# Context turned by DMA as 16-bit halves and joined on chip; values in banks of their own; small products reordered

## The edit

From the second batch on the context is no longer turned by TensorE. One transposing DMA (`turn_ctx`) reads 368 context rows from DRAM as 16-bit halves, 1024 a row, and leaves the low and high half of one number in neighbouring partitions. Four copying DMAs (`part_planes`) part them into two planes; GpSimd writes the low halves (`lower_halves`) and ScalarE the high halves (`upper_halves`) into the 32-bit words of `ctx_bits`, which lie in two of the former tiles of `kmap`; its other three hold the mapped keys, now of one batch at a time. High and low part are then made from `ctx_bits` in one instruction each. Values take the two banks that the transposes held, the transposes of x go to the ring of four, and `kv` stands ahead of the mapped keys, of which tile 2 follows the values of tile 0. The copying and subtracting engines follow that order. Cut to its core:

```diff
+            first_rows = ctx_nat[:, 1]
+            flat_nat = ctx_nat[:].rearrange("p a j d -> p (a j d)").bitcast(U16)
+            turned_ctx = flat_nat[:, 0:2 * KC * SKX].rearrange("p (k t) -> p k t", t=SKX)
+            planes = flat_nat[:, NT * H * 2:NT * H * 2 + 2 * KC * SKX].rearrange("p (w k t) -> p w k t", w=2, t=SKX)
+            ctx_bits = kmap[:].rearrange("p t f -> p (t f)")[:, 0:KC * SKX].rearrange("p (k t) -> p k t", t=SKX)
+            halves = ctx_bits.bitcast(U16).rearrange("p k (t w) -> p k t w", w=2)
...
 
-            def t_ring(last=False):
-                ring = [("x", 0, r) for r in range(GB)]
-                for r in range(GB):
-                    ring += [("ctx", r + 1, j) for j in range(NT) if not (last and r == GB - 1)]
-                return ring
-
-            T_RING = {"sum": t_ring(), "gv": t_ring(), "out": t_ring(), "last": t_ring(last=True)}
+            T_RING = []
+            for r in range(GB):
+                T_RING += [("wo", r, 0)] + [("v", r, j) for j in range(NT)]
 
...
             for r in range(GB):
-                M_RING += [("kt", r, c) for c in range(KC)] + [("kmap", r, i) for i in range(2 * HPC)]
-                M_RING += [("wo", r, 0)] + [("v", r, j) for j in range(NT)]
+                for c in range(KC):
+                    M_RING += ([("x", 0, c)] if r == 0 else []) + [("kt", r, c)]
+                M_RING += [("kmap", r, i) for i in range(2 * HPC)]
                 M_RING += [("qt", 0, c) for c in range(KC)] if r == 0 else []
                 M_RING += [("qmap", 0, p) for p in range(NP)] if r == 0 else []
-            assert not len(T_RING["sum"]) % 2 and not len(T_RING["gv"]) % 2 and not len(M_RING) % 4
...
                 def _(sp):
-                    def load_ctx(g, r):
-                        b = g * GB + r
-                        if not (isinstance(g, int) and g == 0 and r < 2):
-                            sp.wait_ge(ctx_t, (b - 1) * NT)
-                        dst, src = ctx_nat[:, r % 2], ctx_dram[b]
-                        full = NT - 1
-                        sp.dma_start(dst[:, 0:full, :], src[0:full * P, :].rearrange("(j p) d -> p j d", p=P)
-                                     ).then_inc(ctx_ld[r % 2], 16)
-                        sp.dma_start(dst[0:TT[-1][1], full, :], src[full * P:SK, :]).then_inc(ctx_ld[r % 2], 16)
+                    def turn_ctx(b):
+
+                        if b >= 2:
+                            sp.wait_ge(planes_ld, (b - 1) * 64)
+                        row = min(b * SK, B * SK - SKX)
+                        sp.dma_start(turned_ctx, ctx_rows[row:row + SKX, :], transpose=True).then_inc(ctx_turned, 16)
+
+                    def part_planes(b):
+
+                        sp.wait_ge(ctx_turned, b * 16)
+                        if b == 1:
+                            sp.wait_ge(ctx_t, NT)
+                        else:
+                            sp.wait_ge(upper_ok, b - 1)
+                            sp.wait_ge(lower_ok, b - 1)
+                        skip = b * SK - min(b * SK, B * SK - SKX)
+                        for w in range(2):
+                            for i in range(2):
+                                sp.dma_start(planes[i * P // 2:(i + 1) * P // 2, w, :, 0:SK],
+                                             turned_ctx[w:P:2, i:2 * KC:2, skip:skip + SK]).then_inc(planes_ld, 16)
 
...
                     sp.dma_start(bv_bc[:], a["L0_xattn_bv"].partition_broadcast(P)).then_inc(bv_ld, 16)
-                    load_ctx(0, 1)
                     sp.dma_start(gates[:, 0:1], a["g_xattn"].partition_broadcast(P)).then_inc(gates_ld, 16)
                     sp.dma_start(gates[:, 1:2], a["g_ffn"].partition_broadcast(P)).then_inc(gates_ld, 16)
+                    turn_ctx(1)
...
                         for r in range(GB):
+                            b = g * GB + r
+                            if b + 1 < B:
+                                part_planes(b + 1)
                             if r == 1 and mode != "last":
                                 load_x(g + 1)
                             load_w(g, mode, r)
-                            if r < 2:
-                                load_ctx(g, r + 2)
-                            elif mode != "last":
-                                load_ctx(g + 1, r - 2)
-                            b = g * GB + r
                             if b == 2:
                                 load_weight("o", wo_ld)
                             if b == B - 3:
...
                             if b >= 2:
                                 store_attn(b - 2)
+                            if b + 2 < B:
+                                turn_ctx(b + 2)
                             if b == B - 1:
                                 load_gate_value(1)
                             if mode != "sum":
...
+                            lower_halves(b + 1)
                         if b:
                             pool.wait_ge(kv_mm, b)
                         pool.tensor_copy(one_columns(), mask_of(b, NH)).then_inc(ones_ok, 1)
+
+                    def lower_halves(n):
+
+                        pool.wait_ge(planes_ld, n * 64)
+                        if n >= 2:
+                            pool.wait_ge(ctx_lo, NT + n - 1)
+                        pool.tensor_copy(halves[:, :, 0:SK, 0], planes[:, 0, :, 0:SK]).then_inc(lower_ok, 1)
 
                     def rstd(g):
...
+                    def upper_halves(n):
+
+                        act.wait_ge(planes_ld, n * 64)
+                        if n >= 2:
+                            act.wait_ge(ctx_lo, NT + n - 1)
+                        nc.scalar.activation(halves[:, :, 0:SK, 1], planes[:, 1, :, 0:SK], ACT.Copy).then_inc(upper_ok, 1)
+
+                    def hi_ctx(n):
+
+                        act.wait_ge(upper_ok, n)
+                        act.wait_ge(lower_ok, n)
+                        if n >= 2:
+                            act.wait_ge(v_mm, (n - 1) * NT)
+                        nc.scalar.activation(ctxT[n % 2][0][:, :, 0:SK], ctx_bits[:, :, 0:SK], ACT.Copy).then_inc(ctx_hi, 1)
 
...
                                         setup_weight("q", m, WV_DONE + m)
-                                    hi_ctx(g, mode, r + 1, j)
+                                upper_halves(1)
+                                hi_ctx(1)
                             else:
                                 if turns:
-                                    hi_ctx(g, mode, r + 1, 0)
+                                    upper_halves(b + 1)
+                                kv_copy(b - 1)
                                 for j in range(NT - 1):
                                     kmap_lower_out(b, j)
-                                if turns:
-                                    hi_ctx(g, mode, r + 1, 1)
-                                kv_copy(b - 1)
-                                kmap_lower_out(b, NT - 1)
                                 denominators(b - 1)
                                 if g == WO_GROUP:
                                     setup_weight("o", r, LATER_DONE + r)
+                                if turns:
+                                    hi_ctx(b + 1)
+                                kmap_lower_out(b, NT - 1)
                                 if mode == "sum":
-                                    magnitudes(g, r, range(SUM_PER_SLOT - 1))
+                                    magnitudes(g, r, range(SUM_PER_SLOT))
                                 else:
                                     ternary_bf16(g, r)
-                                if turns:
-                                    hi_ctx(g, mode, r + 1, 2)
-                                if mode == "sum":
-                                    magnitudes(g, r, range(SUM_PER_SLOT - 1, SUM_PER_SLOT))
...
                                                 hi.bitcast(F32), ALU.subtract).then_inc(ctx_lo, 1)
+
+                    def lo_ctx(n):
+
+                        dve.wait_ge(ctx_hi, NT + n)
+                        hi, lo = (t[:, :, 0:SK] for t in ctxT[n % 2])
+                        nc.vector.tensor_tensor(lo, ctx_bits[:, :, 0:SK], hi.bitcast(F32), ALU.subtract).then_inc(ctx_lo, 1)
...
                                         setup_weight("q", j - 1, WV_DONE + j - 1)
-                                        lo_ctx(g, mode, r + 1, j - 1)
-                                elif j == 1:
-                                    if g == WO_GROUP:
-                                        setup_weight("o", r, LATER_DONE + r)
-                                    if turns and t < 0:
-                                        lo_ctx(g, mode, r + 1, 2)
+                                elif j == 0 and g == WO_GROUP:
...
+                                    setup_weight("o", r, LATER_DONE + r)
                                 dve.wait_ge(v_mm, b * NT + j + 1)
                                 if j == 0:
                                     dve.wait_ge(bv_ok, b + 1)
```

(133 more changed lines are left out.)

47 lines of the change are left out of this document (18 added, 29 removed).

## The computation

```python
# per batch; x is normalized first, ctx is not
q = heads(layernorm(x), Wq, bq); k = heads(ctx, Wk, bk); v = heads(ctx, Wv, bv)
q_prime = relu(q @ Wqf.T)                     # 100 x 64 per head
k_prime = relu(k @ Wkf.T) * mask              # 361 x 64 per head
kv = k_prime.T @ v                            # 64 x 32 per head
out = (q_prime @ kv) / (q_prime @ sum(k_prime) + 1e-8)
x = x + tanh(g_xattn) * (out @ Wo.T + bo)
x = x + tanh(g_ffn) * ffn(layernorm(x))       # 8-bit activations, ternary weights 512 -> 4096, 2048 -> 512
```

## The kernel as it stood

| | |
|---|---|
| time, median of three | 1281.16 us |
| profiled execution: its time | 1278.35 us |
| profiled execution: its span | 1276.6 us |
| PE (TensorE matmul) busy | 1245.1 us, 98% |
| VectorE, ScalarE, GpSimd busy | 756.1, 551.0, 251.5 us |
| chain that ended last: TensorE, VectorE, DMA | 92%, 3%, 1% |
| matmul lines of keys and values in that chain | L1262 16%, L1263 15%, L1264 15% |
| span from 100 to 700 us | PE busy 600.0, DVE 317.7, ACT 249.2, POOL 72.4 us; granted clock 1.00; DMA share 0.31 |

### Profiler output for the unedited kernel

How to read it: one execution, slowest core, us unless ns; L and a number is a source line. 1 busy time by engine, 2 the same in 40 slices (tenths; PEclk the granted TensorE clock), 3 DMA queues, 4 the chain that set the end, 5 groups by cost and what they waited for, 6 DMA issues and landing times.

```text
span 1276.6 us, 29198 instructions
## 1 busy us (share of the span) xinstructions
PE 1245.1 (98%) x12580; PEld 982.1 (77%) x12580; DVE 756.1 (59%) x1327; ACT 551.0 (43%) x958; POOL 251.5 (20%) x208
## 2 busy tenths in 40 slices
PE   7999999999999999999999999999989999999977
PEld 6898989989898998989899898989745555555533
DVE  5255526535652663565266356526588888888863
ACT  4445444533434343343434344343435554545532
POOL 1011102001110200111020011103124444434421
PEclk9999999999999999999999999999999999999999
DMA  5234414332222323222232322353534344444413
GB/s 181 87 120 143 130 53 133 94 89 65 72 81 73 111 71 90 65 72 83 70 99 83 90 65 72 92 154 82 147 108 126 97 120 102 112 116 106 105 33 83
DMA packets 181034, 123.80 MB, mean 97 GB/s; under 512 B 121826, under 2 KB 146954, under 8 KB 180778
## 3 DMA queue, kind: packets, MB, share of 16 engines
q1 hardware_dynamic: 180682, 121.87, 35.0%
q10 hardware_dynamic: 224, 0.07, 0.0%
HBM read 79.83 MB, written 19.40 MB: 78 GB/s over the span
## 4 chain that ended last, share of the span: by engine, by line
PE 92%; DVE 3%; DMA 1%; issue 1%; POOL 1%; ACT 0%; SPq 0%; ACTq 0%; DVEq 0%; POOLq 0%
PE m_banks L1262 16%; PE m_banks L1264 15%; PE m_banks L1263 15%; PE m_banks L1522 8%; PE bank L1366 7%; PE m_banks L1408 7%; PE bank L1559 6%; PE bank L1522 4%; PE bank L1341 3%; PE m_banks L1495 2%; PE bank L1381 2%; PE bank L1262 2%; PE bank L1264 2%; PE bank L1263 2%; PE bank L1349 1%
## 5 line engine op out<-in xcount | busy, mean ns | idle before, releaser
L795 ACT ACTIVATE kT_qT<-m_banks,bias_col 128x361 f32<-128x361 f32 x128 | 71.8, 563 | 239.5 <-PE m_banks L1264 239.5
L1262 PE MATMUL m_banks<-ctxT_hi,wkT_hi 128*128 128x362 f32 x512 | 172.7, 337 | 0.2 <-issue 0.2
L1154 DVE SCALAR_TENSOR_TENSOR vones<-m_banks,maskT,bv_masked 128x512 f32<-128x512 f32 (+1 forms) x96 | 72.0, 750 | 164.6 <-PE m_banks L1264 162.8
L1263 PE MATMUL m_banks<-ctxT_lo,wkT_hi 128*128 128x362 f32 x512 | 168.7, 329 | 0.0
L1264 PE MATMUL m_banks<-ctxT_hi,wkT_lo 128*128 128x362 f32 x512 | 168.3, 329 | 0.0
L945 DVE TENSOR_TENSOR ctxT_lo<-bank,ctxT_hi 128x512 fp32r<-128x512 f32 (+1 forms) x95 | 62.7, 660 | 171.8 <-ACT ctxT_hi L690 171.6
L1262 PE MATMUL m_banks<-wvT_hi,ctxT_hi 128*128 128x512 f32 (+1 forms) x384 | 157.7, 411 | 0.0
L595 POOL TENSOR_TENSOR bv_masked<-bv_bc,maskT 128x1536 f32<-128x1536 f32 x32 | 89.8, 2807 | 329.3 <-DVE vones L1154 324.0
L1264 PE MATMUL m_banks<-wvT_hi,ctxT_lo 128*128 128x512 f32 (+1 forms) x384 | 151.2, 394 | 0.0
L1263 PE MATMUL m_banks<-wvT_lo,ctxT_hi 128*128 128x512 f32 (+1 forms) x384 | 150.8, 393 | 0.0
L1522 PE MATMUL m_banks<-wgvT,hT 128*128 128x512 bf16 x560 | 130.0, 382 | 7.1 <-DVE u L1066 7.1
(11 more groups left out here) (148 smaller groups left out, 2200.9 us busy)
## 6 DMA issues: line engine op xcount, KB each, us to landing
w_stage<-in_L_ffn_w_gv SPq DMA_DIRECT2D x32, 512.0 KB, 4.2
ctx_nat<-in_ctx SPq DMA_DIRECT2D x31, 512.0 KB, 5.1
w_stage<-in_L_ffn_w_out SPq DMA_DIRECT2D x16, 512.0 KB, 4.2
ctx_nat<-in_ctx SPq DMA_DIRECT2D x32, 210.0 KB, 5.4
attn_scratch<-attn_sb SPq DMA_DIRECT2D x32, 200.0 KB, 4.1
attn_in<-attn_scratch SPq DMA_DIRECT2D x25, 256.0 KB, 3.2
x_in<-in_x SPq DMA_DIRECT2D x25, 256.0 KB, 3.5
out_dram<-o_sb SPq DMA_DIRECT2D x25, 256.0 KB, 2.3
```

The costliest lines, as they stand in the source:

```text
L795: nc.scalar.activation(kT[:, c, :], m_bank(("kt", r, c))[:, 0:SK], ACT.Identity, bias=bias_col[:, 1, c:c + 1]).then_inc(kt_ok, 1)
L1154: nc.vector.scalar_tensor_tensor(value_columns(j, n), m_bank(("v", r, j))[0:n, :].rearrange("p (h e) -> p h e", e=HD), maskT[0:n, j, b:b + ...
L1262: nc.tensor.matmul(out_, lh, rh, start=(k == 0), stop=False)
L1263: nc.tensor.matmul(out_, lh, rl, start=False, stop=False)
```

## On the chip

Change in run time: +2.4%.

The changed kernel took 1311.89 us (median; 1310.16 to 1315.76) against 1281.02 us before, a ratio of 1.0237 with a 95% interval of 1.0207 to 1.0267: 31 us slower, where 35 us less was forecast.

The account below looks back on a forecast made before the run. The prediction took TensorE to bound the attention phase: 1281 us before, less 38 us for the context's transposes, plus 3 us for stalls, gives 1246 us, 8 times in 10 between 1237 and 1280 us.

Parts of the forecast that it names:

- That TensorE bounds the attention phase and the time of its transposes leaves the kernel: Attention phase: TensorE alone in the chain of waits; removing context transposes saves 1.23 us a batch, 38 us over 31 batches.
- That the transposition would hold SyncE 7.2 us and land after 8.5, and the parting take some 6 us,: SyncE's queue: estimate for the 368 x 1024 transposing DMA, scaled 5.75 times from a smaller one, and four parting copies.
- That SyncE's turn would just fit,: SyncE's queue: transposition, parting and the waiting weight store take some 21 us, within a turn of about 23 us.
- the 3 us taken off for stalls in the opening and in the first two groups: Opening and first two groups: weight-sum loads hold the queue up, costing 3 us of the saving.
- The way to the other side that was named: Transposition at half rate, 14.4 us: SyncE's turn some 28 us, 3 us more in 24 batches, some 1340 us; slower overall 0.18.

## Looking back

### Why the prediction was wrong

**The main cause** of the slower kernel is the place of the new DMA in the order in which SyncE issues. In the first two groups, eight batches, SyncE issues three weight loads a batch, and the third waits for a sum of magnitudes that ScalarE makes at the end of that same batch. The transposing DMA of the batch after next was put behind that load, the copies that part its halves behind the transposition, and ScalarE takes the parted halves ahead of its copy of the key-value sums, for which TensorE waits, and ahead of its next magnitude sum. That is a loop: one turn took 32.7 us where that batch had taken 24.4 us, and the eight batches took 256.3 us in place of 224.8 us. With the transposition issued ahead of the third load and nothing else changed the kernel took 1278.4 us in place of 1311.9: 33.5 us less, 32.6 of it in those eight batches. That the order is the cause is shown by this run. How it acts is shown in part: of the 20.7 us that TensorE stood idle in the eight batches, 9.3 us are the loop's end, the wait for ScalarE's copy, and 2.0 us a wait for VectorE; another 9.3 us are three waits that no semaphore explains, which fell to 2.8 us with the same move, and the reason for that is open.

**That TensorE bounds the attention phase and the time of its transposes leaves the kernel** was right where nothing else holds TensorE up. They were priced at 1.23 us a batch, 38 us in all. Once the waits were taken away, an interval between batches that had been 24.35 us was 23.29 us: 1.06 us a batch, 33 us over 31 batches. The term was 5 us too large. In the changed kernel itself the premise failed: TensorE's share of the chain that ended last fell from 92% to 71%.

**That the transposition would hold SyncE 7.2 us and land after 8.5, and the parting take some 6 us,** was too high for the first and too low for the second: the transposition held SyncE 4.3 us (median; 3.2 to 10.4) and landed after 7.1 us (median; 5.3 to 12.4), the parting took some 9 us from its first issue. The Trainium skill's "DMA: Bandwidth & Descriptors", section "Rules for kernel authors", advises against two transfers to disjoint partition halves, since they serialize; the parting is issued in such halves, and no run here issued it otherwise.

**That SyncE's turn would just fit,** 21 us in a batch of 23, held nearly in the groups behind the first two, where its turn stayed at 24.5 us. This was a sum of durations against a period. It did not ask which issue waits for which engine's work of the same batch, and so could not see a loop.

**The step that failed** is the 3 us taken off for stalls in the opening and in the first two groups, "where the loads of the weight sums hold the queue up". The place and the reason were right, the size was not: the opening lost 7.0 us, with one wait of 7.5 us for ScalarE's copy at its end, and the eight batches took 31.5 us more, where without their transposes they should have taken 8 x 1.06 = 8.5 us less: 47 us in place of 3. The 3 us came without a working, and what they left out is that the wait of the third load closes a loop. About half of the 40 us of the eight batches came through the clock: beside the 20.7 us of waits, some 19 us are work at the lower clock. TensorE's granted clock was 0.90 from 100 to 300 us, and 0.98 and 1.00 in the two halves of that stretch once the load stood behind the transposition.

**The way to the other side that was named** had the right mechanism (SyncE's turn lengthens, ScalarE waits for the parted halves ahead of its copy of the key-value sums, TensorE behind it) and the wrong trigger: not a transposition at half its rate, but a wait ahead of it in SyncE's order. It also put the loss into 24 batches; the kernel lost most of it in the opening and the first eight.

**A second step failed, smaller.** Nothing was counted for the reordered products. The key-value products now stand directly behind the keys, so they start 8 us into a batch and not 10.8 (the eight transposes, 0.87 us, and the first mapped keys, 1.94 us, had stood between). VectorE needs about 9 us until the bank they write is read: the last values 0.75, normalization 4.3 (or row statistics, some 3 to 5), reciprocals 2.6, half of the attention rows 1.2. Before, this had been covered; in the changed kernel the key-value products waited for it about 1 us, seven times. In the later groups, from the third on, the attention products of the batch ahead of each such wait waited 0.7 to 1.25 us for ScalarE's copy of the sums, since the parting stands behind the weight store. With the transposition ahead of the third load and the parting ahead of the store that second wait went, but GpSimd's copy of the low halves now fell into VectorE's normalization and statistics, the wait for VectorE grew to as much as 2.6 us, and the kernel took 1292.8 us; with the normalization then put behind the attention rows 1275.0 us, and with the row statistics there too 1262.6 us, 1.1% below the kernel before (ratio 0.9885, 0.9840 to 0.9929). So the two moves of VectorE's work are worth 30 us with an early parting. In the changed kernel itself 16 us are missing in the 20 later batches (21 expected at 1.06 us each, 5.5 found): TensorE waited 5.2 us for VectorE, 4.6 us for ScalarE's copy and 1.1 us without a semaphore in them, and the other 5 us were not followed.

**What stays open:** of the 17 us between the forecast of 1246 us and those 1262.6 us, 5 are the over-priced transposes; the rest lies in the opening, in the first two groups and in single intervals of the later groups, and was not followed. With the transposition ahead of the third load and ScalarE's copy of the sums ahead of the upper halves the kernel took 1296.2 us: the later batches lost 12.5 us over the transposition moved alone, with TensorE's waits that no semaphore explains up from 0.8 to 13.2 us. What makes these waits, here and in the first eight batches, was not settled.

### What to carry to other kernels

Before a transfer is put into an engine's in-order queue, read each wait ahead of it and ask whether the engine that ends that wait needs this transfer's data later: if so it is a loop, and where it is longer than a batch's own work its length, not the sum of busy times, is the new period. Taking work out of the engine that sets the time also takes away the cover that it gave to others; list what each following operation waits for and how early it would now come. Price a wait on TensorE at more than its length, since the work behind it may run at the lower clock: of the 40 us lost in the first eight batches here, 19 came that way.

### What the runs showed of the hardware

The clock fell after short waits. With the transposition ahead of the third load, TensorE waited 1.42 us for the key-value sums at 321.90 us; from 323.3 to 330.0 us its granted clock was 0.53, and the attention products took 1.61 us in place of 0.85. With parting ahead of the store, the 9 us behind a wait of 2.58 us ran at 0.50. Not every wait did that: in the changed kernel behind a wait of 0.71 us the matmuls of the values started every 0.23 us, as before, and the granted clock from 468.8 to 475 us was 1.00.

GpSimd's copy of 16-bit halves can hold VectorE up. In the run with parting ahead of the store the timeline shows (start us, us, engine, line):

```profile
424.31 1.77 DVE L1019 TENSOR_SCALAR x_rstd<-x_mv 100x4 f32<-100x4 f32 x1
...
424.20 1.85 POOL L636 COPY kmap<-ctx_nat 128x1444 uint16<-128x1444 uint16 x1
```

The small operation of 100 x 4 elements, 0.17 us in the kernel after, ends with the copy, at 426.08 and 426.05 us. By the Trainium skill's "SBUF — State Buffer", section "Who interferes with whom", VectorE in its two-port modes and GpSimd exclude each other for a whole instruction; this trace agrees. The normalization of x took 5.78 us there in place of 4.26 us, with a GpSimd copy inside it (449.25 to 451.29 us).

TensorE had waits that no semaphore explains, marked "issue", of up to 4 us amid the small products: 3.13, 2.76 and 3.44 us in the first 300 us of the kernel after. The 2.59 us at 433.66 us, in the run with the transposition ahead of the third load and the key-value sums copied ahead of the upper halves, coincide with one packet of the instruction queue while the DMA engines were busy (the DMA queues from 433.6 to 436.3 us: packets, MB, share):

```profile
q1 hardware_dynamic: 1077, 0.35, 119.8%
q8 instruction: 1, 0.02, 2.5%
```

Each of the three waits of the kernel after has one such packet in its stretch too. That the fetch of instructions is what waits there is a guess; no run tested it.
